# The opening of a two-layer recurrent and attention kernel as one stage, with column-tiled thought layers between convolution taps

## What was changed

The block `norm_and_decay` and the classes of the thought are gone, and all of it is part of the block `mixer`. The last token of each sequence is loaded and normalised by itself for the thought. The time steps are computed with heads on the partitions, in four column groups of TensorE (one for each sequence), and turned afterwards. The way up of a thought layer is 8 matmuls with 256 columns, in four column groups of 32; the hidden vector then fills 128 partitions by 256 columns, gets its bias on VectorE and its gelu on ScalarE, is turned in two transposes and copied by ScalarE; the way down is 8 matmuls in four column groups, whose four parts are copied to SBUF and folded by a matmul with a selection matrix. TensorE puts one half piece between two links of the chain, VectorE one or two convolution taps. The thought's weights come over ScalarE's DMA queue in part. What comes behind, the trips of the scan, the attention and the experts, is not edited.

```diff
--- before.py
-BETWEEN = ((2, 3, 4), (5, 6, 7), (8, 9), (10, 11))
...
-    def up(self, n):
-
-        pe, s, w = self.pe, self.s, self.w
-        pe.wait_ge(s.th_normed, n + 1)
-        self.turn(w["normed"])
-        pe.wait_ge(s.th_T, n + 1)
-        if n == 0:
-            for k in range(KD):
-                mm = pe.matmul(self.row[0:B, 0:D], w["xT"][:, k, :], w["agg"][:, k, :], start=(k == 0), stop=(k == KD - 1))
-            mm.then_inc(s.th_row_ready, 1)
-        else:
-            for j in range(HT):
-                for k in range(KD):
-                    mm = pe.matmul(self.h[:, j * B:(j + 1) * B], w["d1"][:, k, j * 128:(j + 1) * 128], w["xT"][:, k, :],
-                                   start=(k == 0), stop=(k == KD - 1))
-            mm.then_inc(s.th_h_ready, 1)
...
-    def down(self, n):
-        pe, s, w = self.pe, self.s, self.w
-        pe.wait_ge(s.th_gelu, n)
-        for j in range(HT):
-            mm = pe.matmul(self.row[0:B, 0:D], w["hT"][:, j, :], w["d2"][:, j, :], start=(j == 0), stop=(j == HT - 1))
-        mm.then_inc(s.th_row_ready, 1)
...
-            norm_and_decay(nc, m, io)
...
-            th = ThoughtTensor(pe, m, s, bank)
-            th.rows()
-            pieces(0)
-            th.up(0)
-            pieces(1)
-            for n in range(1, LNS):
-                between = BETWEEN[n - 1]
-                th.up(n)
-                pieces(between[0])
-                th.down(n)
-                pieces(*between[1:])
-            th.broadcast()
...
+            def half_piece(n):
+
+                i = n // 2
+                pe.wait_ge(s.na_xn_lo, 2 * PIECES[i][1] + n % 2 + 1)
+                if n == 0:
+                    pe.wait_ge(s.na_xnT, 2 * KD)
+                if n == 2:
+                    pe.wait_ge(s.na_xnT, 3 * KD)
+                proj(0, i // 2, i, i % 2, batches=(n % 2,))
...
+            def steps():
+
+                pe.wait_ge(s.na_mats, 32)
+                pe.wait_ge(s.na_xnT, 4 * KD)
+                for k in range(KD):
+                    for b in range(B):
+                        mm = pe.matmul(bank[2][b * H:(b + 1) * H, :], w_dt[:, k, :], m.xnT[:, k, b * T:(b + 1) * T],
+                                       start=(k == 0), stop=(k == KD - 1))
+                mm.then_inc(s.na_dtraw, 1)
...
+            def th_up(n):
+
+                pe.wait_ge(s.th_T, n + 1)
+                pe.wait_ge(s.th_d1_loaded, 80)
+                for k in range(KD):
+                    for j in range(4):
+                        mm = pe.matmul(right[j * 32:(j + 1) * 32, :], xT[:, k, :], f["d1"][:, k, j * D:(j + 1) * D],
+                                       start=(k == 0), stop=(k == KD - 1))
+                mm.then_inc(s.th_h_ready, 1)
+
+            def th_turn_hidden(n):
+                pe.wait_ge(s.th_gelu, n)
+                for t in range(2):
+                    mm = pe.transpose(left[:, t * 128:(t + 1) * 128], hidden[:, t * 128:(t + 1) * 128], m.ident[:, :])
+                mm.then_inc(s.th_h_turned, 1)
+
+            def th_down(n):
+                pe.wait_ge(s.th_hT, n)
+                pe.wait_ge(s.th_d2_loaded, 16)
+                for t in range(2):
+                    for j in range(4):
+                        mm = pe.matmul(right[j * 32:(j + 1) * 32, :], hT[:, t, j * 32:(j + 1) * 32], f["d2"][:, 2 * j + t, :],
+                                       start=(t == 0), stop=(t == 1))
+                mm.then_inc(s.th_part_ready, 1)
+
+            def th_fold(n):
+
+                pe.wait_ge(s.th_part, n)
+                pe.wait_ge(s.na_sel, B)
+                pe.matmul(left[0:B, :], f["sel"], part, start=True, stop=True).then_inc(s.th_row_ready, 1)
...
+            th_turn(0)
+            turn_tokens(0)
+            th_aggregate()
+            turn_tokens(1)
+            th_turn(1)
+            turn_tokens(2)
+            th_up(1)
+            half_piece(0)
+            turn_tokens(3)
+            th_turn_hidden(1)
+            half_piece(1)
+            steps()
+            th_down(1)
+            half_piece(2)
+            th_fold(1)
+            half_piece(3)
+            turn_steps()
+            for n in range(2, K_STEPS + 1):
+                at = 4 + 5 * (n - 2)
+                th_turn(n)
+                half_piece(at)
+                if n == 2:
+                    sums()
+                th_up(n)
+                half_piece(at + 1)
+                th_turn_hidden(n)
+                half_piece(at + 2)
+                th_down(n)
+                half_piece(at + 3)
+                th_fold(n)
+                half_piece(at + 4)
+            th_turn(K_STEPS + 1)
+            half_piece(19)
+            th_broadcast()
+            for n in range(20, 2 * NP):
+                half_piece(n)
+            pe.wait_ge(s.na_csd, 1)
+            pe.wait_ge(s.na_cs_kept, 1)
+            pe.wait_ge(s.na_rows_kept, 1)
+            pe.wait_ge(s.th_bc_done, 1)
...
+            def gelu(n):
+                act.wait_ge(s.th_h_biased, n)
+                act.activation(hidden, hidden, ACT.Gelu).then_inc(s.th_gelu, 1)
+                act.wait_ge(s.th_h_turned, n)
+                act.activation(hT[:, :, :].rearrange("p t x -> p (t x)"), bank[3][:, 0:D], ACT.Copy).then_inc(s.th_hT, 1)
...
+            keep_tokens(0)
+            keep_tokens(1)
+            act.wait_ge(s.na_w0, 16)
             high((0, 0, 0))
-            hidden = [between[0] for between in BETWEEN]
-            for i in range(NP + 1):
-                if i < NP:
-                    if i in hidden:
-                        n = hidden.index(i) + 1
-                        act.wait_ge(s.th_h_biased, n)
-                        act.activation(m.thought["hT"], m.thought["hT"], ACT.Gelu).then_inc(s.th_gelu, 1)
-                    tap(0, i, i, i % 2)
-                    high(weights_split_after(i, 0, 0), i + 1)
-                if i > 0:
-                    fin(0, i - 1, i - 1, (i - 1) % 2, (i - 1) // 2)
+            keep_tokens(2)
+            gelu(1)
+            keep_tokens(3)
+            first_tap(0)
+            act.preload_act_table_set("natural_log_exp_and_others")
+            act.wait_ge(s.na_per_head, 16 * (B + 1))
+            act.activation(f["A"], f["A"], ACT.Exp).then_inc(s.na_eA, 1)
+            act.wait_ge(s.na_biased, 1)
+            act.activation(ab, raw, ACT.Abs).then_inc(s.na_abs, 1)
+            act.wait_ge(s.na_abs, 1)
+            act.activation(ab, ab, ACT.Exp, scale=-1.0).then_inc(s.na_exp, 1)
+            act.wait_ge(s.na_exp, 1)
+            act.activation(ab, ab, ACT.Ln, bias=1.0).then_inc(s.na_ln, 1)
+            first_tap(1)
+            first_fin(0)
+            gelu(2)
+            first_tap(2)
+            act.preload_act_table_set("natural_log_exp_and_others")
+            act.wait_ge(s.na_rows_kept, 1)
+            act.activation(ecs_rows, cs_rows, ACT.Exp).then_inc(s.na_rows_exp, 1)
+            act.wait_ge(s.na_csd, 1)
+            act.activation(m.tab[:, 1, :, :].rearrange("p (b c) h -> p c b h", c=CH), relu.rearrange("p (c b h) -> p c b h", c=CH, b=B), ACT.Exp)\
+                .then_inc(s.na_tabs, 1)
+            act.activation(m.tab[:, 2, :, :].rearrange("p (b c) h -> p c b h", c=CH), tot.rearrange("p (c b h) -> p c b h", c=CH, b=B), ACT.Exp)\
+                .then_inc(s.na_tabs, 1)
+            first_fin(1)
+            first_tap(3)
+            first_fin(2)
+            first_tap(4)
+            first_fin(3)
+            gelu(3)
+            first_tap(5)
+            first_fin(4)
+            first_tap(6)
+            first_fin(5)
+            first_tap(7)
+            gelu(4)
+            for i in range(6, NP):
+                first_fin(i)
+                if i + 2 < NP:
+                    first_tap(i + 2)
...
+            def conv_tap(u, i, slot, j, k):
+
+                ch, half = PIECES[i]
+                if k == 1:
+                    wait(dve, s.tap_done, j + 1)
+                dst = m.conv[u][ch][:, 2 * half:2 * half + 2, k:T]
+                if k > 1:
+                    wait(dve, s.conv_chain, 2 * j + k - 1)
+                dve.scalar_tensor_tensor(dst, piece[slot][:, :, 0:T - k], tap_w(u, ch, TAPS - 1 - k), dst,
+                                         ALU.mult, ALU.add)\
+                    .then_inc(s.conv_chain if k < TAPS - 1 else piece_read[slot], 1)
...
+            def th_norm(n):
+
+                src, gamma, beta = (x4, 0, 1) if n == 0 else (state, 3, 4)
+                dve.wait_ge(s.th_aggr, n + 2)
+                dve.scalar_tensor_tensor(hat4, src, mv4[:, 0:1], rows[0:B, gamma, :], ALU.subtract, ALU.mult).then_inc(s.th_hat, 1)
+                dve.wait_ge(s.th_rstd, n + 2)
+                dve.wait_ge(s.th_hat, n + 1)
+                dve.scalar_tensor_tensor(normed, hat4, rstd4, rows[0:B, beta, :], ALU.mult, ALU.add).then_inc(s.th_normed, 1)
+                if n > 0:
+                    dve.tensor_tensor(biased, state, rows[0:B, 5, :], ALU.add).then_inc(s.th_biased, 1)
...
+            def taps(*numbers):
```

(178 more changed lines are left out.)

441 lines of the change are left out of this document (168 added, 273 removed).

## The program it belongs to

```python
xn = _layernorm(x)
# attn of layer 0
proj = xn @ Win.T                        # x_ssm, z, B, C and dt_raw
dt = softplus(dt_raw + dt_bias)          # (4, 512, 32)
xc, Bc, Cc = silu(_causal_conv(...))     # 4 taps each
decay = exp(dt * -exp(A_log))
# scan over time: h = decay * h + dt*xc (x) Bc ; y = h . Cc
# ffn of layer 0
t0 = layer_norm(xn, in_gamma, in_beta)
thought = t0[:, -1, :] @ agg_w + agg_b   # one row per sequence
for _ in range(4):
    t = layer_norm(thought, pn_gamma, pn_beta)
    t = gelu(t @ d1_w + d1_b)            # 256 -> 1024
    thought = thought + (t @ d2_w + d2_b) # 1024 -> 256
broadcast = thought @ bc_w + bc_b
```

## The kernel as it stood

| what | before |
| --- | --- |
| time, median of 3 runs | 2104.87 us (2098.14 to 2111.92) |
| the profiled execution, its own time | 2107.98 us |
| its span in the profile | 2106.2 us |
| TensorE matmul busy | 1841.4 us, 87% of the span |
| VectorE busy | 1370.7 us, 65% |
| ScalarE busy | 1062.6 us, 50% |
| GpSimd busy | 822.7 us, 39% |
| granted TensorE clock, mean | 0.948 of full speed |

### Its profile

The page is one execution under the profiler, slowest core; times in us unless marked ns, Lnnn a source line. Parts: engine busy times, 40 slices in busy tenths (PEclk is TensorE's granted clock), DMA queues, the critical chain, the costliest instruction groups (busy, mean ns, idle before and its releaser), DMA issues. The chain is left out here.

```text
span 2106.2 us, 32957 instructions
## 1 busy us (share of the span) xinstructions
PE 1841.4 (87%) x11624; PEld 1480.9 (70%) x11624; DVE 1370.7 (65%) x2041; ACT 1062.6 (50%) x1800; POOL 822.7 (39%) x818
## 2 busy tenths in 40 slices
PE   6888998998998998998989987478897989898997
PEld 5666777777777777777777766366675667676765
DVE  4657777877877777687777762377764555545553
ACT  2446656666656666566566562111104644545462
POOL 3015445545444545444455355110002443434341
PEclk9889999999999999999999997679997999999999
DMA  4102222233232233232222222500001000000000
GB/s 126 44 16 63 79 84 74 76 85 81 63 86 82 66 80 84 66 85 71 82 73 80 65 76 61 191 0 1 0 0 37 1 1 12 1 10 0 11 1 11
DMA packets 175482, 111.85 MB, mean 53 GB/s; under 512 B 8720, under 2 KB 172208, under 8 KB 175024
## 3 DMA queue, kind: packets, MB, share of 16 engines
q1 hardware_dynamic: 175344, 109.91, 18.8%
HBM read 107.00 MB, written 2.88 MB: 52 GB/s over the span
## 5 line engine op out<-in xcount | busy, mean ns | idle before, releaser
L828 DVE SCALAR_TENSOR_TENSOR conv<-piece,w,conv 128x1022 f32<-128x1022 f32 (+2 forms) x480 | 612.3, 1278 | 161.1 <-ACT conv L726 149.6
L77 PE MATMUL piece<-xnT_hi,w_hi 128*128 128x512 f32 x768 | 326.5, 425 | 9.8 <-DVE conv L828 8.5
L79 PE MATMUL piece<-xnT_hi,w_lo 128*128 128x512 f32 x768 | 308.1, 401 | 0.0
L78 PE MATMUL piece<-xnT_lo,w_hi 128*128 128x512 f32 x768 | 307.8, 401 | 0.0
L1899 DVE TENSOR_REDUCE at_nm<-at_S 128x1 f32<-128x128 f32 (+3 forms) x256 | 119.5, 486 | 190.5 <-PE at_S L1691 189.9
L959 POOL TENSOR_TENSOR rn<-r 128x128 f32<-128x128 f32 x64 | 25.7, 402 | 517.1 <-ACT r L746 517.1
L726 ACT ACTIVATE conv<-piece,w 128x1024 f32<-128x1024 f32 x160 | 177.6, 1110 | 93.4 <-PE piece L79 93.4
L737 ACT ACTIVATE conv<-conv 128x1024 f32<-128x1024 f32 x160 | 169.3, 1058 | 98.2 <-DVE conv L828 97.5
L1819 ACT ACTIVATE at_P<-at_S,at_nm 128x128 f32<-128x128 f32 (+3 forms) x256 | 136.1, 532 | 160.0 <-DVE at_nm L1899 159.1
L77 PEld LDWEIGHTS piece<-xnT_hi,w_hi 128*128 128x128 f32 x768 | 150.1, 195 | 44.0 <-DVE conv L828 14.2
L79 PEld LDWEIGHTS piece<-xnT_hi,w_lo 128*128 128x128 f32 x768 | 148.7, 194 | 34.3
(11 more groups left out here) (266 smaller groups left out, 4065.6 us busy)
## 6 DMA issues: line engine op xcount, KB each, us to landing
L<-cs_rows SPq DMA_DIRECT2D x64, 512.0 KB, 5.1
ecs<-ecs_rows SPq DMA_DIRECT2D x48, 512.0 KB, 5.5
rsB<-rs_rows SPq DMA_DIRECT2D x128, 128.0 KB, 3.1
w<-in_w_pack SPq DMA_DIRECT2D x16, 778.0 KB, 4.9
conv<-in_x SPq DMA_DIRECT2D x8, 512.0 KB, 5.5
conv<-in_d_w SPq DMA_DIRECT2D x2, 1024.0 KB
wo<-in_w_out SPq DMA_DIRECT2D x8, 256.0 KB, 2.8
mi_ew<-in_expert_w SPq DMA_DIRECT2D x1, 2048.0 KB
```

Of the source, the lines that this page charges most:

```text
L77: pe.matmul(out, w[0], x[0], start=first, stop=False)
L78: pe.matmul(out, w[0], x[1], start=False, stop=False)
L79: return pe.matmul(out, w[1], x[0], start=False, stop=last)
L828: dve.scalar_tensor_tensor(dst, piece[slot][:, :, 0:T - k], tap_w(u, ch, TAPS - 1 - k), dst, ALU.mult, ALU.add)\
```

## Timing with the edit

Faster: a run takes 0.78% less time than it did.

The changed kernel takes 2081.27 us, the median of 14 runs (2074.91 to 2091.74), against 2098.28 us for the kernel before in as many runs (2086.61 to 2111.92). The ratio is 0.9922, with a 95% interval from 0.9905 to 0.9939: faster by 17 us, well under the 44 us that were forecast, and 20 us above the forecast time. (The forecast started from 2104.87 us, the median of three runs; over 14 runs the kernel before is 6.6 us lower, so the time is off by 20 us and the gain by 27.)

What follows compares the result with a forecast made beforehand. VectorE was to bound the opening: from the first tap at 29 us, 38 us taps, 13 links, 10 steps, sums and low halves, 10 waits start the scan at 100 us, saving 44: 2104.9 - 44 = 2061 us, range 2042 to 2084.

Steps and rivals of the forecast that it cites:

- VectorE's own work would be the limit: First tap to scan: VectorE, in program order, sets the pace, from about 29 us to the scan's start at 100 us.
- 10 us of waits: First tap to scan: VectorE waits 10 us for the gelu link, with its table load, and for evicted pieces.
- nine operations of 0.4 us: Thought links on VectorE: some nine operations of 0.4 us a layer, 13 us after the first.
- the pieces would start at about 22 us: Opening: steps and sums move under the projections, so pieces start at about 22 us instead of 49.
- the first tap at 29: Opening: VectorE's first convolution tap comes at about 29 us, from which the stretch to the scan is counted.
- near 25 us of TensorE time would be saved, all of it on the chain: Thought layers: new matmuls, about 3 us a layer, replace 22.1 and 14.5 us, saving near 25 us on the chain.
- the low clock was the doubt: Opening's low clock may fall on the scan instead if it belongs to elapsed time, giving back about 5 to 15 us.
- The strongest way to the other side: Scan and after: clock lower by a twentieth over 1960 us adds up to 90 us, 2150 us; slower by over 1%: 0.03.

## Afterwards

### Why the prediction was wrong

The direction was right: the forecast was faster by 44 us, to 2061 us, and the kernel became faster by 17 us, to 2081.27 us. All of the gain lies ahead of the scan, whose first matmul moved from 144.16 to 128.00 us, and what follows it takes the same 1962 us as before. The forecast had put it at 100 us. The missing 28 us fall into two halves: 14.6 us between the first tap and the scan, and 13.4 us ahead of the first tap.

**The step that failed most: that VectorE's own work would be the limit between the first tap and the scan, with 10 us of waits.** The stretch was forecast at 71 us, of which 61 were work. It took 85.6 us. The work was over-estimated (55.2 us; in its sum nine operations of 0.4 us in each of three layers stood as 13 us, where they make 10.8, and they took 9.1), but VectorE idled for 30.4 us, three times the forecast. 25.5 us of that are waits for TensorE at links of the thought. The main cause is how the links stand in the orders of the engines. A link, half a microsecond to 2 us long, stands on TensorE behind a half piece or the cumulated sums; a half piece may wait for a convolution tap; and VectorE reaches that tap only after its wait for another link. With thought layers 2 to 4 left out, the scan started 33.0 us earlier, although these layers have only 9.1 us of vector work. With the same instructions, the links put ahead of the half pieces that wait for later taps, and on ScalarE one gelu ahead of a first tap, it started 11.25 us earlier and the time fell to 2070.36 us. The stretch was then 74.5 us long, against the 71 forecast. With layers 3 and 4 run bare, ahead of the pieces, it started 8.3 us later: the interleaving hid, on balance, 8.3 of 20.8 us, where the forecast took most of them as hidden (one profile, at a lower clock of 0.75 in the stretch).

**That the pieces would start at about 22 us and the first tap at 29.** They started at 31.89 and 42.41 us. I had counted durations of the opening and not who stands behind whom in it. By the trace, the way up of layer 1 stands behind the turn of the third sequence's tokens, which waits for norms ending at 24.67 us; the low half of the first weights stands on VectorE behind the hidden vector, which ends at 31.4; and the first tap behind the time steps (8.62 us of idle VectorE) and the parts of layer 1. Moving that low half alone brought the first half piece to 29.47 us, the first tap to 38.97 and the scan to 125.73. The other 10 us were read and not tested. The norms of the tokens were also slower than before, 9.5 against 5.5 us for 16 (below).

**That near 25 us of TensorE time would be saved, all of it on the chain.** The saving was about right (36.6 to 15.6 us for the layers' matmuls, 21 us; 3.9 us a layer where the forecast had about 3, from 0.15 us an operation, which no row gave), its place was not. TensorE was busy for 77.92 of 89.30 us from the first tap to the scan before, and for 57.78 of 85.59 us after: 20.1 us less work made the stretch 3.7 us shorter, and the rest became idle time. With the layers put back in their old form, inside the new stage, the ways up and down took 35.5 us of TensorE again, and the scan started only 5.0 us later. That the new form has three more links a layer (the turn of the hidden vector, the copy of the parts and the fold), each of which can wait, may be a part of the reason; no run parts it from the rest. The stage as a whole, with the steps and sums under the projections, brought the other 11.2 us of the 16.2.

**That the low clock was the doubt.** It was not handed on to the scan: there the granted clock was 1.00 from 200 to 260 us, against 0.94 in the profile before, and from the scan to the end it was 0.95 in both. Inside the opening it was 0.82 between the first tap and the scan, for which the forecast's sum had no term: six half pieces of the opening ran at the lower level, 1.2 us longer each. Eight filler matmuls ahead of each of six pieces raised the clock to 0.84 only and left the scan's start at 129.83 us. How much a full clock would give here stays open; some 8 us behind the first tap is what the rows have in it, an estimate, and a part of what the order of the links gave may be the clock's (0.82 to 0.86).

The strongest way to the other side, 2150 us by a lower clock in all of the scan, showed nowhere.

### What to carry to other kernels

When a serial chain is laid between other work on engines that each run in program order, its price is not the sum of its operations but the waits at its links. Write down, for each link, the last instruction on another engine that everything ahead of it in its queue needs; where that is a later one than the link's own input, move the link ahead. To split a chain into more and finer links lets more work in between, but adds a place to wait at each. Here 20 us of cheaper matmuls brought 5 us, and a change of order alone 11 us. In a forecast, lay out the queues of the engines in order of time before adding up durations, and take an engine as the new limit only if nothing it does has to wait for an engine that waits for it.

### What the runs showed of the hardware

The norms of the tokens (four `tensor_scalar` of 128 by 256 on VectorE) took 3.40 us where a GpSimd operation on 128 by 1024 values ran beside them and 1.35 to 1.38 us where none did. Timeline of the changed kernel, and of the kernel before:

```profile
21.21 2.33 POOL L1113 TENSOR_TENSOR xnT_lo<-conv,xnT_hi 128x1024 fp32r<-128x1024 f32 x1
21.27 3.40 DVE L846 TENSOR_SCALAR conv<-conv,S,rstd 128x256 f32<-128x256 f32 x4 [0.58 <-POOL rstd L71]
```

```profile
16.12 1.38 DVE L195 TENSOR_SCALAR conv<-conv,mv,rstd 128x256 f32<-128x256 f32 x4
```

The same shows on the small operations of the thought: a norm operation of 4 by 256 that takes 0.47 us took 1.95 us while GpSimd worked on the 128 by 1024 differences.

```profile
93.10 0.46 DVE L858 SCALAR_TENSOR_TENSOR conv<-conv 4x256 f32<-4x256 f32 x1
93.22 2.12 POOL L1026 TENSOR_TENSOR L<-L,tabp 128x1024 f32<-128x1024 f32 x1
...
93.67 1.95 DVE L861 SCALAR_TENSOR_TENSOR conv<-conv 4x256 f32<-4x256 f32 x1
```

The Trainium skill, page "SBUF — State Buffer", section "SBUF: two separate sides", says that GpSimd and some forms of VectorE operation share one pair of ports, and that of the two the one which starts second is blocked for the whole of the other's operation. The trace agrees: the slow groups are those under a GpSimd operation, and in the last rows the operation that began at 93.10, ahead of GpSimd's, kept its 0.46 us, while the one that began at 93.67 ended at 95.62, after GpSimd's at 95.34. No run here took the GpSimd operation away. By it the new stage pays 4 us on VectorE for having the low halves of the tokens made early (9.5 against 5.5 us), which before ran after the norms.
